# Four graph layers on one core: the adjacency result of step 2 is read within the same tile's selection, and loops announce their closing branch

### Which function is being tuned?

```python
# layer 0, X = S-normed input, two steps:
for s in range(2):
    logits = (Xa @ W1) @ W2 @ (Xa @ W3).T
    # nucleus: keep the largest probabilities of each row up to a mass of 0.9
    A  = softmax(where(keep, logits, -inf))
    Xf = Rf @ Xf          # adjacency, rows normalized
    Xb = Rb @ Xb          # adjacency, columns normalized
    Xa = A @ Xa           # attention
    Z  = Z + (Xf @ U1[s] + Xb @ U2[s] + Xa @ U3[s])
out = layernorm(X + Z) * gamma + beta
# layers 1 to 3: one product with adj each, with their own normalizations
```

### What was edited?

Two things. In step 2 `take_s`, the read of the adjacency product, stands in the same tile's selection between `keep` and `settle`, one tile earlier than before, and its call in the tail falls away. And every loop of every engine is made by a helper that passes `hint_back_edge=True`, so that the loop announces its closing branch; the bounds are the same.

```diff
+        def loop(eng, first, end):
+
+            return nc.Fori(first, end, engines=bass.OrderedEngineSet([eng.engine]), hint_back_edge=True)
...
-                with act.Fori(1, HALF - 1) as j:
+                with loop(act, 1, HALF - 1) as j:
                     frame(2 * j, 0)
                     frame(2 * j + 1, 1)
...
                         if taken > 2:
                             take_z(f - 3)
                         if taken > 1:
-                            take_s(1, f - 2)
                             take_attention(1, f - 2)
                         find_threshold(1, f, odd)
                         keep(1, odd)
+                        if taken > 0:
+                            take_s(1, f - 1)
                         settle(1, f, odd)
...
-                with v.Fori(2, HALF - 1) as j:
+                with loop(v, 2, HALF - 1) as j:
                     frame(2 * j, 0, taken=3)
                     frame(2 * j + 1, 1, taken=3)
...
                     take_z(T - 3)
-                    take_s(1, T - 2)
                     take_attention(1, T - 2)
                     take_s(1, T - 1)
                     take_attention(1, T - 1)
```

More of the change, by code:

```diff
@@ L338, in _ @@
                 step0(i)
-            with sp.Fori(3, T - 1) as i:
+            with loop(sp, 3, T - 1) as i:
                 step0(i, i - 3)
@@ L403, in _ @@
             step1(3)
-            with sp.Fori(4, T) as f:
+            with loop(sp, 4, T) as f:
                 step1(f)
@@ L446, in _ @@
                 layer(1)
-                with sp.Fori(1, HALF - 1) as j:
+                with loop(sp, 1, HALF - 1) as j:
                     layer(2 * j, (0, j))
@@ L589, in _ @@
             add_columns(0, 0, 1)
-            with pool.Fori(0, HALF - 1) as j:
+            with loop(pool, 0, HALF - 1) as j:
                 first_step(2 * j, 0)
@@ L595, in _ @@
             add_columns(T - 1, 1, 2 * T)
-            with pool.Fori(0, HALF) as j:
+            with loop(pool, 0, HALF) as j:
                 second_step(2 * j, 0)
@@ L655, in take_xt @@
                     act.wait_ge(wq_split, 1)
-                with act.Fori(0, HALF) as j:
+                with loop(act, 0, HALF) as j:
                     for b in range(2):
@@ L779, in _ @@
                 layer(3)
-                with act.Fori(2, HALF) as j:
+                with loop(act, 2, HALF) as j:
                     layer(2 * j, (0, j))
@@ L809, in batched_stats @@
                 stats = cand[:, 0:6 * T].rearrange("p (t k) -> p t k", t=T)
-                with v.Fori(0, T) as t:
+                with loop(v, 0, T) as t:
                     v.bn_stats(stats[:, t, :], src[:, t, :])
@@ L851, in projections @@
                     v.wait_ge(pt_made, T)
-                with v.Fori(0, HALF) as j:
+                with loop(v, 0, HALF) as j:
                     for b in range(2):
@@ L916, in exact_path @@
                 v.drain()
-                with v.Fori(0, EXACT):
+                with loop(v, 0, EXACT):
                     v.tensor_tensor(mid, lf[:, 0:1], hf[:, 0:1], ALU.add)
@@ L1334, in _ @@
                 layer(1)
-                with v.Fori(1, HALF) as j:
+                with loop(v, 1, HALF) as j:
                     layer(2 * j, (0, j))
@@ L1378, in projections @@
                 middle = (HALF + 1) // 2
-                with pe.Fori(1, middle) as j:
+                with loop(pe, 1, middle) as j:
                     for b in range(2):
@@ L1383, in projections @@
                     pe.wait_ge(m0_in[1], 32)
-                with pe.Fori(middle, HALF) as j:
+                with loop(pe, middle, HALF) as j:
                     for b in range(2):
@@ L1568, in _ @@
                     frame(f, f % 2, ready=f)
-                with pe.Fori(2, HALF - 1) as j:
+                with loop(pe, 2, HALF - 1) as j:
                     frame(2 * j, 0)
@@ L1614, in _ @@
                 adjacency(pass_no, 3)
-                with pe.Fori(2, HALF) as j:
+                with loop(pe, 2, HALF) as j:
                     for odd in range(2):
```

### Where does the old version spend its time?

The page is one execution under the profiler, slowest core; times in us unless marked ns, Lnnn a source line. Parts: engine busy times, 40 slices in busy tenths (PEclk is TensorE's granted clock), DMA queues, the critical chain, the costliest instruction groups (busy, mean ns, idle before and its releaser), DMA issues.

```text
span 3376.1 us, 61107 instructions
## 1 busy us (share of the span) xinstructions
PE 2683.8 (79%) x19762; PEld 1958.8 (58%) x19762; DVE 2397.8 (71%) x5890; ACT 1866.0 (55%) x1823; POOL 572.3 (17%) x1211
## 2 busy tenths in 40 slices
PE   0757878778776458998888888988059999999899
PEld 0345656656565125555555555555048888888788
DVE  4477777777776587787777777784667776677565
ACT  1467777777773477777777777772012222333333
POOL 0133323232330122222222222220000000000000
PEclk9979999999997779999999999999579999999999
DMA  4123222232323002222222222223313333455565
GB/s 148 41 83 115 96 107 103 100 110 90 120 84 105 7 21 72 76 67 73 75 67 73 74 67 69 74 76 90 126 41 122 121 121 111 155 169 167 166 215 169
DMA packets 205961, 334.79 MB, mean 99 GB/s; under 512 B 93696, under 2 KB 152576, under 8 KB 205824
## 3 DMA queue, kind: packets, MB, share of 16 engines
q1 hardware_dynamic: 205824, 333.30, 30.7%
HBM read 241.24 MB, written 61.34 MB: 90 GB/s over the span
## 4 chain that ended last, share of the span: by engine, by line
issue 35%; PE 27%; DVE 13%; POOLq 11%; DVEq 7%; POOL 4%; ACT 1%; DMA 1%; SPq 1%; ACTq 0%
PE acc L1508 4%; PE acc L1509 4%; PE acc L1510 4%; DVEq L1066 3%; PE acc_z L1508 3%; PE acc_z L1510 3%; PE acc_z L1509 3%; DVE cand L980 3%; POOL wide L505 3%; POOLq L526 2%; DVE late L974 1%; DVE pb L974 1%; DVE a_l L803 1%; PE acc L1513 1%; PE acc L1514 1%
## 5 line engine op out<-in xcount | busy, mean ns | idle before, releaser
L1508 PE MATMUL acc<-m0h,a_h 128*128 128x257 f16 (+1 forms) x1352 | 371.2, 275 | 123.9 <-DVE m0l L1243 122.4
L637 ACT ACTIVATE pt<-acc 128x512 f16<-128x512 f32 (+1 forms) x416 | 225.8, 543 | 329.0 <-PE acc L1439 202.4
L1462 PE MATMUL acc_p<-m0h,pt 128*128 128x257 f16 x1352 | 374.7, 277 | 0.5 <-ACTq L649 0.5
L1508 PE MATMUL acc<-wide,a_h 128*128 128x512 f16 (+1 forms) x1014 | 368.5, 363 | 8.2 <-DVE wide L1306 8.2
L1464 PE MATMUL acc_p<-m0h,pt 128*128 128x257 f16 x1352 | 372.4, 275 | 0.0
L1463 PE MATMUL acc_p<-m0l,pt 128*128 128x256 f16 x1352 | 370.2, 274 | 0.0
L1510 PE MATMUL acc<-m0h,a_l 128*128 128x257 f16 (+1 forms) x1352 | 369.7, 273 | 0.0
L1509 PE MATMUL acc<-m0l,a_h 128*128 128x256 f16 x1352 | 368.7, 273 | 0.0
L1509 PE MATMUL acc<-wide,a_h 128*128 128x512 f16 (+1 forms) x1014 | 367.2, 362 | 0.0
L1510 PE MATMUL acc<-wide,a_l 128*128 128x512 f16 (+1 forms) x1014 | 365.6, 361 | 0.0
L683 ACT ACTIVATE dump<-e,minus_one 128x3327 f16<-128x3327 f32 x104 | 319.1, 3068 | 5.9 <-issue 1.9
(11 more groups left out here) (319 smaller groups left out, 6754.8 us busy)
## 6 DMA issues: line engine op xcount, KB each, us to landing
a<-adj_t SPq DMA_DIRECT2D x104, 832.0 KB, 4.5
e<-adj_t SPq DMA_DIRECT2D x52, 832.0 KB, 4.5
da_h<-a_h SPq DMA_DIRECT2D x52, 416.0 KB, 2.5
da_l<-a_l SPq DMA_DIRECT2D x52, 416.0 KB, 3.2
a_h<-da_h SPq DMA_DIRECT2D x52, 416.0 KB, 3.3
a_l<-da_l SPq DMA_DIRECT2D x52, 416.0 KB, 3.9
a<-adj_n SPq DMA_DIRECT2D x26, 832.0 KB, 4.5
e<-adj_n SPq DMA_DIRECT2D x26, 832.0 KB, 4.6
```

The source lines that it names most:

```text
L637: act.activation(pt[:, half, 4 * g:4 * g + blocks(g), :].rearrange("p t c -> p (t c)"), wt[g % 2][:, 0:w], ACT.Copy, scale=SCALE_P).then_i ...
L1462: mm(acc_p[:, 0:D + 1], ph, m0h[:, kt, 0:D + 1], start=kt == 0, stop=False)
L1508: mm(acc[:, 0:width], wh, mh, start=(pass_no > 1 and kt == 0), stop=False)
```

### How long did it take before?

| | before |
|---|---|
| median of 3 runs | 3379.42 us (3378.11 to 3380.34) |
| the profiled execution | 3378.18 us, span 3376.1 us |
| TensorE busy | 2683.8 us (79%) |
| VectorE busy | 2397.8 us (71%) |
| ScalarE busy | 1866.0 us (55%) |
| GpSimd busy | 572.3 us (17%) |
| TensorE / VectorE busy in 1150 to 1700 us | 440.64 / 430.26 us of 550, granted clock 0.87 |
| TensorE / VectorE busy in 2900 to 3376 us | 446.73 / 304.20 us of 476, granted clock 0.99 |

### What was expected?

The prediction took step 2's loop through ScalarE and GpSimd as the bound, 41.6 to 43.0 us per tile against 44.5. Gaining 1.5 to 2.9 us over 24 tiles gives 36 to 70, taken as 57: 3322 us, range 3298 to 3354.

### What happened to the run time?

The edit cost 1.7% of the run time.

The changed kernel takes 3435.55 us (median of 4 runs, 3433.87 to 3438.08) against 3378.77 us for the kernel before in the same runs: ratio 1.0167, 95% interval [1.0155, 1.0180]. It is 57 us slower, where 57 us faster was forecast.

A forecast was written before the change was run, and what follows sets the result against it.

The forecast's parts named there:

- TensorE's wait of 3.8 us per tile for that read: Step 2, before each adjacency product: 88.0 us over 23 tiles should vanish, leaving TensorE at most 40.7 us per tile.
- The loop named as the longest: Step 2, through ScalarE and GpSimd: 83.2 us for two tiles, 41.6 each, or 43.0 if the branch isn't hidden.
- VectorE's own pace of work: Step 2, VectorE without its wait for logits: 41.3 us per tile without the closing branch's stop, 42.7 with it.
- VectorE's wait for logits: Step 2, VectorE: 40.5 us in 11 waits, 3.7 us each, taken as the slack it has there.
- The closing branch: End of VectorE's step-2 loop: adds 2.7 us every second tile, most of it hidden once announced.
- Step 1 and the rest: Step 1 and the last three passes, outside step 2: should hardly move.
- The forecast's way to a slower kernel: Announcing stalls the queue: 2.7 us more per closing, 130 us lost against 36 gained, about 3473 us; slower 0.04.

### Why was the prediction wrong?

- **The main cause.** The step that failed: the forecast held that with the read of the adjacency product moved a tile ahead, TensorE's wait of 3.8 us per tile for that read would vanish and its tile could fall to 40.7 us. The wait did vanish, but its time was never on the path that sets the tile. A few microseconds later TensorE stood still anyway, 1.14 us, for the first kept weights, which ScalarE copies only after an exponential and two sums. With the read out of the way TensorE reached that point sooner and waited 6.93 us there in one piece; the weights came 10.48 us after the exponential, to the hundredth as before. In one tile of two this pause is followed by 4.6 us at a granted clock of 0.50, 1.2 GHz, in the stretch from the weights to the next logits that sets the tile: 32.74 us instead of 30.60. In the other tile it is 2.7 us, and the stretch takes 31.62 us. Before the change the low-clock stretch lay ahead of the wait for the weights and was hidden. Tiles of step 2 went from 44.5 to 46.1 us on average. With the move alone, and no loop announcing its branch, the kernel took 3415.9 us, 36 us over the kernel before; with idle products added that keep TensorE busy up to the weights, it took 3377.4 us, the time of the kernel before, with a granted clock of 1.00 ahead of the weights and behind them.
- The Trainium skill, "TensorE: Matmul & The Clock Gate" (Wait — 56ns, not 53.3ns?), states a start-to-start time of 426.7 ns for products of 512 columns at the low clock and 215.7 ns at the high one. The trace agrees: 0.42 to 0.43 us behind the long pause, 0.21 to 0.22 later.
- **The loop named as the longest was not.** The forecast took two bounds for step 2: the loop from exponential to threshold level through ScalarE and GpSimd and back, 41.6 us a tile, and VectorE's own pace of work, 41.3 us, or 42.7 with the stop at its closing branch. The loop that bound is another: exponential, two sums, weights (10.48 us), TensorE's uninterrupted rest of the tile (30.60), logits back to the exponential (3.41), together 44.49 us, the measured tile. It doesn't hold the read at all. VectorE's wait for logits, which the forecast counted as slack, was this loop closing.
- **The gain was there, behind one more edit.** With the move and 12 instead of 4 of the 26 blocks of the adjacency product ahead of the weights, and no announcements, the kernel took 3326.8 us: 5.2 us of TensorE's work moved from that loop into the pause, and the tile fell to 42.6 us. That is the pace that the forecast worked out for VectorE with its stop at the closing branch, 42.7 us; this term held. That the time lies near the 3322 us forecast is luck: it took an edit that the change doesn't have, and no announcement.
- **The closing branch.** That announcing it shortens VectorE's stop there was right: from 4.2 to 1.9 us in step 2, 2.3 of the 2.7 us forecast. That this would shorten the tile was wrong, since VectorE then waited for logits: with the announcements alone step 2 took 1096.6 us against 1096.4. In the kernel before, two packets on an instruction queue (q14) fall into each of the stops that end at 1612.90, 1702.48 and 1791.24 us; with the announcements alone none falls into those that end at 1622.34, 1711.29 and 1800.37 us. The profile doesn't say for which engine they were. The Trainium skill, "Runtime: NRT & Kernel Launch" (Instruction fetch mechanics), says that a taken branch whose target isn't among the instructions at hand must have it fetched before execution goes on. These packets agree with that.
- **Step 1 and the rest were to hardly move.** They lost 18 to 19 us to the announcements: the kernel with these alone took 3397.95 us, 18 us over the kernel before, and in its trace 19 us are lost outside step 2. Part of it sits in short loops on VectorE, which pay on every turn: a loop of 26 turns that gathers statistics took 13.78 us instead of 11.74, some 0.08 us a turn. The forecast's way to a slower kernel feared another 2.7 us at each closing of the large loops; the closing of VectorE's got shorter instead, and the cost was small and sat in the short loops and in step 1.

In sum: each alone, the move costs some 36 us and the announcements 18, together 54 of the 57 us measured.

### What carries over to other kernels?

Before a wait is counted as gain, follow its engine to its next wait: if something else stands there with little slack, the time only moves. Look for the loop whose legs add up to the measured period, and check that the wait is in one of its legs. And look at where an engine's pauses lie, not only how long they are: two short ones ahead of a hidden stretch can be cheaper than one long one ahead of the work that sets the pace.

### What did the runs show of the hardware that wasn't expected?

- An announced closing branch isn't free in a short loop. Timelines of VectorE's statistics loop, before, then after (with the move alone it took 11.73 us, with announcements alone 13.78):

```profile
16.93 11.74 DVE L811 BATCH_NORM_STATS2 cand<-wide  x26
```

```profile
17.25 13.78 DVE L815 BATCH_NORM_STATS2 cand<-wide  x26
```

- In step 1, where VectorE stood only 0.3 us at a tile boundary with a closing branch and 0.2 us at one without, the announcements lengthened its idle time at the branch on the flag, from 1.8 to 2.1 us a tile. Over 24 waits of step 1 it is 43.5 us before, 43.4 with the move alone, 49.8 with announcements alone and 49.7 with both. Why an announced closing branch makes another branch slower is open.
- With the low-clock stretch gone the tile came back to 44.50 us and no lower, although TensorE did 5.6 us more work in each: here work in a pause ahead of the binding leg cost nothing, and against the move alone it gained 38.5 us.
